# One transposing transfer for each tile of x, and another order of SyncE's issues and of POOL's low parts

### Which function is being tuned?

```python
x = x + wkv(w, u, layernorm(x), ctx)    # a decayed running sum over the 256 rows, per channel:
#   y[t] = (past_num + E * v[t]) / (past_den + E),  E = exp(u + k[t])
z = layernorm(x)
out = z @ W.T                           # W: 1024 x 1024
probs = softmax(z @ gate_w.T)           # 8 experts, the best 2 kept and renormalised, times 16
h = einsum('th,erh->etr', z, A)         # rank 16 per expert
out = out + einsum('etr,eor->to', h * wmat.T[:, :, None], B)
x = x + out
```

### What does the change do?

- A tile's high and low part lie next to each other in `x_parts`, and one transposing transfer of 128x2048 turns both; it is issued when both parts are ready. Before, two transfers of 128x1024 were issued, the first when the high part was ready.
- SyncE issues tile 1's transfer ahead of the loads of x and ctx, and the moves of e ahead of the second load of x.
- POOL does the low part of tile 0 ahead of the `quotient` of q = 1, and that of tile 1 after the `keys` at the end of the step, that is ahead of the `quotient` of q = 3; before, both stood behind these quotients.

```diff
-        x_parts = sb("x_parts", [P, 2, J, CH, P], F16)
-        x_hi, x_lo = x_parts[:, 0], x_parts[:, 1]
+        x_parts = sb("x_parts", [P, J, 2, CH, P], F16)
+        x_hi, x_lo = x_parts[:, :, 0], x_parts[:, :, 1]
...
             def turn_x(b, j):
 
                 wait(sp, S["out_summed"], b.ago(1).count(4, 2 * j + 2))
-                for part, ready in enumerate(("half_ready", "rest_ready")):
-                    wait(sp, S[ready], b.count(2, j + 1))
-                    sp.dma_start_transpose(x_parts[:, part, j], x_half[:, j, part]).then_inc(x_moved[j], 16)
+                wait(sp, S["half_ready"], b.count(2, j + 1))
+                wait(sp, S["rest_ready"], b.count(2, j + 1))
+                sp.dma_start_transpose(x_parts[:, j].rearrange("p a c t -> p (a c) t"),
+                                       x_half[:, j].rearrange("p a h -> p (a h)")).then_inc(x_moved[j], 16)
 
             def step(s):
                 if s.ago(3).real:
                     store(s.ago(3), 1)
                 if s.loop is None and s.number == 1:
                     sp.wait_ge(S["set_split"], SETUP)
+                if s.ago(2).real:
+                    turn_x(s.ago(2), 1)
                 if s.ago(-2).real:
                     load_x(s.ago(-2), 0)
                 if s.ago(-1).real:
                     wait(sp, S["v_turned"], s.count(PAIRS, 0))
                     load_ctx(s.ago(-1))
-                if s.ago(2).real:
-                    turn_x(s.ago(2), 1)
+                if s.ago(-1).real:
+                    move_e(s.ago(-1))
                 if s.ago(-2).real:
                     load_x(s.ago(-2), 1)
-                if s.ago(-1).real:
-                    move_e(s.ago(-1))
                 if s.ago(1).real:
                     turn_x(s.ago(1), 0)
                 if s.ago(2).real:
...
             def step(s):
                 for q in range(PAIRS):
+                    if q == 2 and s.ago(1).real:
+                        rest_x(s.ago(1), 0)
                     last = (s, q - 1) if q else (s.ago(1), PAIRS - 1)
                     if last[0].real:
                         quotient(*last)
-                    if q == 0 and s.ago(2).real:
-                        rest_x(s.ago(2), 1)
-                    if q == 2 and s.ago(1).real:
-                        rest_x(s.ago(1), 0)
                     coming = (s, q + 1) if q < PAIRS - 1 else (s.ago(-1), 0)
                     if coming[0].real:
                         keys(*coming)
+                    if q == 3 and s.ago(1).real:
+                        rest_x(s.ago(1), 1)
...
-                wait(act, x_moved[j], b.ago(1).count(32, 32))
+                wait(act, x_moved[j], b.ago(1).count(16, 16))
...
-                wait(pe, x_moved[j], b.count(32, 32))
+                wait(pe, x_moved[j], b.count(16, 16))
```

More of the change, by code:

```diff
@@ L199, in wkv_ffn @@
         w_stages = [xb[:, 3:5].rearrange("p s j h -> p (s j) h"), xn[:, :, :],
-                    x_parts[:].rearrange("p a j c t -> p (a j c t)").bitcast(F32).rearrange("p (m h) -> p m h", m=2)]
+                    x_parts[:].rearrange("p j a c t -> p (j a c t)").bitcast(F32).rearrange("p (m h) -> p m h", m=2)]
         w_rows = [(stage, m) for stage in w_stages for m in range(stage.shape[1])]
```

### What did one profiled run look like?

The page is one execution under the profiler, slowest core; times in us unless marked ns, Lnnn a source line. Parts: engine busy times, 40 slices in busy tenths (PEclk is TensorE's granted clock), DMA queues, the critical chain, the costliest instruction groups (busy, mean ns, idle before and its releaser), DMA issues.

```text
span 1930.5 us, 39003 instructions
## 1 busy us (share of the span) xinstructions
PE 1828.7 (95%) x11226; PEld 1009.2 (52%) x11226; DVE 1755.7 (91%) x4152; ACT 1625.0 (84%) x3353; POOL 1554.3 (81%) x1417
## 2 busy tenths in 40 slices
PE   3199999999999999999999999999999999999999
PEld 2155555555555555555555555555555555555554
DVE  6899999999999999999989999989999999999982
ACT  5788888889888889889888888888988888988852
POOL 1688888878888888888878888878888888888870
PEclk9599999999999999999999999999999999999999
DMA  9377887787777788678778778778778878877742
GB/s 240 93 168 184 177 198 181 182 186 186 178 189 187 181 182 189 180 186 198 182 171 201 181 173 198 185 173 193 185 176 192 193 175 185 200 180 184 173 96 66
DMA packets 461351, 343.79 MB, mean 178 GB/s; under 512 B 295080, under 2 KB 427176, under 8 KB 461104
## 3 DMA queue, kind: packets, MB, share of 16 engines
q1 hardware_dynamic: 461104, 340.96, 74.2%
HBM read 139.50 MB, written 67.11 MB: 107 GB/s over the span
## 4 chain that ended last, share of the span: by engine, by line
PE 47%; SPq 18%; DVE 17%; DMA 10%; issue 6%; POOL 2%; ACT 1%; DVEq 0%; POOLq 0%
PE out_ps L601 11%; PE out_ps L602 11%; PE out_ps L603 11%; DMA x_parts<-x_half 9%; SPq L317 7%; SPq L308 6%; SPq L301 3%; PE yx_ps L577 3%; DVE v_t L712 3%; DVE q_ps L736 2%; DVE xb L753 2%; DVE den L746 2%; PE hl_ps L585 2%; DVE p_ps L736 2%; POOL ek L372 2%
## 5 line engine op out<-in xcount | busy, mean ns | idle before, releaser
L601 PE MATMUL out_ps<-w_hi,x_parts 128*128 128x512 f16 x2048 | 777.6, 380 | 0.0
L602 PE MATMUL out_ps<-w_lo,x_parts 128*128 128x512 f16 x2048 | 777.6, 380 | 0.0
L603 PE MATMUL out_ps<-w_hi,x_parts 128*128 128x512 f16 x2048 | 777.4, 380 | 0.0
L372 POOL TENSOR_TENSOR ek<-e_t,grow 128x512 f32<-128x512 f32 x256 | 326.6, 1276 | 215.1 <-DVE e_t L712 215.1
L736 DVE TENSOR_TENSOR_SCAN q_ps<-own_ps,ek 128x255 f32<-128x255 f32 x512 | 327.2, 682 | 73.5 <-POOL ek L372 67.8
L380 POOL TENSOR_TENSOR ekv<-ek,v_t 128x512 f32<-128x512 f32 x256 | 325.9, 1273 | 52.4 <-DVE v_t L712 33.3
L400 POOL TENSOR_TENSOR y_t<-num,den 128x510 f32<-128x510 f32 x256 | 325.3, 1271 | 31.8 <-ACT den L499 12.8
L603 PEld LDWEIGHTS out_ps<-w_hi,x_parts 128*128 128x128 f16 x2048 | 200.2, 98 | 242.2 <-issue 0.6
L601 PEld LDWEIGHTS out_ps<-w_hi,x_parts 128*128 128x128 f16 x2048 | 200.4, 98 | 191.8 <-issue 0.6
L602 PEld LDWEIGHTS out_ps<-w_lo,x_parts 128*128 128x128 f16 x2048 | 200.3, 98 | 186.4 <-issue 0.5
L406 POOL TENSOR_TENSOR x_half<-xn,x_half 128x1024 f16<-128x1024 f32 x128 | 273.4, 2136 | 18.2 <-ACT x_half L491 18.2
(11 more groups left out here) (120 smaller groups left out, 3372.4 us busy)
## 6 DMA issues: line engine op xcount, KB each, us to landing
xb<-in_x_dram SPq DMA_DIRECT2D x128, 512.0 KB, 5.0
ctx_sb<-in_ctx_dram SPq DMA_DIRECT2D x256, 256.0 KB, 6.8
e_quad<-e_nat SPq DMA_DIRECT2D x1024, 64.0 KB, 2.0
out_dram<-xb SPq DMA_DIRECT2D x128, 512.0 KB, 3.0
x_parts<-x_half SPq DMA_TRANSPOSE x256, 3.9
xb<-in_L_ffn_W_dram SPq DMA_DIRECT2D x1, 2048.0 KB, 9.5
xn<-in_L_ffn_W_dram SPq DMA_DIRECT2D x1, 1024.0 KB, 11.7
x_parts<-in_L_ffn_W_dram SPq DMA_DIRECT2D x1, 1024.0 KB, 13.7
```

The lines of the kernel that those rows point to most:

```text
L372: nc.gpsimd.tensor_tensor(ek[:, i], e_t[:, i], grow[:, 2 * q:2 * q + 2, :], ALU.mult).then_inc(S["ek_ready"], 1)
L601: nc.tensor.matmul(out_ps[o][:, :], x_hi[:, j, k, :], w_hi[:, k, at], start=(k == 0), stop=False)
L602: nc.tensor.matmul(out_ps[o][:, :], x_hi[:, j, k, :], w_lo[:, k, at], start=False, stop=False)
L603: nc.tensor.matmul(out_ps[o][:, :], x_lo[:, j, k, :], w_hi[:, k, at], start=False, stop=False)
```

### How fast was the old version?

| what | value |
|---|---|
| time, median of 3 runs | 1937.36 us (1936.59 to 1939.32) |
| the profiled execution's own time | 1932.35 us |
| its span, first to last instruction | 1930.5 us |
| TensorE (PE) busy | 1828.7 us, 95% |
| VectorE (DVE) busy | 1755.7 us, 91% |
| ScalarE (ACT) busy | 1625.0 us, 84% |
| POOL busy | 1554.3 us, 81% |
| DMA queue, packets' time as a share of 16 engines | 74.2% |
| transposing transfers | 256, 3.9 us from issue to landing (median) |

### What happened to the run time?

Run time went up by 3.0%.

The kernel became slower: 1994.97 us (1994.19 to 1997.2) against 1936.97 us before, a ratio of 1.0300 with a 95% interval of 1.0282 to 1.0317. That is 58 us, or 0.91 us in each of 64 batches.

The account below looks back on a forecast made before the run. The prediction took TensorE to set the period, held up only by x_parts waits worth at most 27 us; about 40% of these were to remain as gain, 11 us off, giving 1926 us, between 1908 and 1948.

Parts of the forecast that it names:

- TensorE sets the period and waits only for x_parts: TensorE's steady part: waits for x_parts, 16.4 us in 1100 us or 1.5%, so at most 27 us can be given back.
- The low part ahead of the quotient makes y_t of q = 3 come 1.27 us too late: On POOL: y_t had 0.87 us of slack before TensorE read it; behind the low part it comes 2.14 us later.
- TensorE slips once against POOL and VectorE: TensorE was to slip once, then wait little, its results having slack on VectorE: about 40% of 27 us remain, 11 us.
- the 40%: Share of the 27 us of TensorE's waits for x_parts expected to remain as gain, 11 us.
- SyncE's order brings tile 0's transfer forward by up to 3.8 us: On SyncE: tile 0's transfer up to 3.8 us earlier, two to three given back to a 512 KB load of x ahead.
- The strongest way to the other side: TensorE's slip handed round through VectorE and POOL, 1.27 us in each of 64 batches: about 1991 us; slower outcomes 0.27.
- 81 us of lateness: In the slower case, y_t's 1.27 us of lateness at TensorE returning in each of 64 batches.

### Why was the prediction wrong?

The forecast was 1926 us, 11 us faster; measured were 1994.97 us, 58 us slower.

In a step POOL makes four quotients y_t, one for each pair of chunks (q = 0 to 3), and the low parts of two tiles; TensorE turns y_t, and VectorE adds the result to x.

- *TensorE sets the period and waits only for x_parts, at most 27 us can come back.* Right for the kernel before. The waits for x_parts also went away in the changed kernel, but because its step had grown to 29.43 us and the transfers had time, not because TensorE got further.
- *The low part ahead of the quotient makes y_t of q = 3 come 1.27 us too late for TensorE.* Right: TensorE waited 1.1 us for it in nearly each step.
- *TensorE slips once against POOL and VectorE and then waits little, as its results have slack on VectorE; about 40% of the 27 us remain, 11 us.* This step failed. A slip is paid once only if nothing leads back from the late engine to the early one. Here it does, within one step: y_t, TensorE's products of tile 0, VectorE's residual and eviction, which now waited up to 0.6 us each for TensorE in nearly every step, then e_t, POOL's ek, and the next y_t. So the lateness came back in each of the 64 batches, and no row stood behind the 40%. The kernel before allows an estimate: TensorE's step of 28.07 us, less the 0.87 us by which y_t was early there, is a loop of 27.2 us; with the low part's 2.14 us it is 29.3 us, and 29.43 us were measured. In the old place the low part didn't lie on this loop, since y_t had left ahead of it.
- **The main cause is this one instruction's place.** With tile 1's low part alone moved ahead of the quotient, and all else as before, the kernel took 1996.14 us, a ratio of 1.0298 (1.0273 to 1.0322), the whole loss, and its y_t were 29.44 us apart. With it alone put back in the changed kernel, the time was 1958.48 us; with tile 0's put back as well, 1957.72 us.
- *SyncE's order brings tile 0's transfer forward by up to 3.8 us, of which a load directly ahead of it gives two to three back.* This was wrong too, and the result hides it, as the long step leaves room for it. The gain is in the one transfer: alone it took 1929.33 us, a ratio of 0.9952 (0.9938 to 0.9966). Tile 1's transfer ahead of the loads turned this into 1.0065: its issue did shrink, to 1.74 and 1.94 us in two steps where it had been 5.26 and 4.63, but SyncE stood 5.2 us a step at the low part instead of 2.0 us, which took the saving away. The load directly ahead of tile 0's transfer turned the ratio into 1.0073, though it moved the landing by 1.0 us only (from 4.3 to 5.3 us).
- *The strongest way to the other side, the slip handed round, 1991 us.* This came about, at 1994.97 us, and the forecast had given all slower outcomes a chance of 0.27. It had 81 us of lateness less 27 us of waits removed, 54 us; the lateness and the removed waits came to 58 us together.

What stays open: by which path tile 1's early transfer makes TensorE wait longer. The transfers themselves did not take longer to land there, 4.3 us in the median against 5.3 us with the one transfer alone.

### What carries over to other kernels?

Slack at one wait says what a delay costs once; whether it is paid in each step is decided by the loop that leads from the late result back to its own next turn. Sum the loop (here an estimated 27.2 us against a step of 28.07 us) before putting an instruction on it, and look for the edges that close it on engines that work through a fixed order: an eviction or a residual that reads what the late engine wrote. On a queue that issues in order, try an item whose input isn't there yet behind the items that can go (ahead of them it cost 1.1% here), and keep a big load away from the place directly ahead of a transfer that an engine waits for (1.2% here). A wait can cost more than its own length: look at the granted clock behind the long ones.

### What did the runs show of the hardware?

- One transposing transfer of 128x2048 is shorter to issue than two of 128x1024: 1.70 and 1.93 us (1070.94 and 1099.60 us of the run with it alone) against 2.63 us for a pair at the same place before (1041.18 us). The DMA queue carried 457008 packets instead of 461104, 32 fewer for each of 128 pairs.
- The length of an issue depends on what stands ahead of it: in the same run tile 1's transfer, behind the loads of x and ctx, took 5.26 and 4.63 us (1082.75 and 1111.03 us); issued ahead of these loads, it took 1.74 and 1.94 us. The Trainium skill says in "Perfetto Trace Analysis", section "Summary: the profiler window per engine type", that the slice of such a transfer leaves out the movement of the data. The trace agrees where the queue is quiet: the issue at 1070.94 took 1.70 us, and its transfer 4.3 us to land.
- TensorE's granted clock can fall behind a wait and stay low after it. With tile 1's transfer ahead of the loads, TensorE stood still for 3.41, 3.08 and 3.33 us before 417.55, 998.01 and 1289.79 us, and ran at 1.2 in place of 2.4 GHz for some us behind each, 8.5 us lost; in the kernel before, whose longest wait in 400 to 1500 us was 1.9 us, the granted clock over this stretch was 1.00.
